# The last tiles of a self attention reordered, with small operations moved between engines

## The diff under test

Only layer 0's self attention and the beginning of its ternary network change. The main loop gives up its last round: seven rounds remain, and the eighth (Z) is written out by hand with A, B_ and C, in new orders on TensorE, ScalarE and VectorE. weigh_cam (the tanh times layer_weight) moves from VectorE to ScalarE, next to cam_gate. The rounding of the network's inputs moves from ScalarE to GpSimd for the first three pairs of tiles (round_x_wide); the fourth stays on ScalarE. The statistics of the first pair are taken one round sooner, and GpSimd takes its rstd after seven of the nine steps of round_weights. Two hunks that only pass names on are cut.

```diff
@@ -346,7 +346,7 @@
         dve.wait_ge(meant, 1)
         nc.vector.reciprocal(inverse[:], m.ffn_mean[:]).then_inc(inverted, 1)
 
-    def round_weights(pool):
+    def round_weights(pool, seven):
         count = [0]
 
         def after(ins):
@@ -354,6 +354,8 @@
             count[0] += 1
             ins.then_inc(stepped, 1)
             pool.wait_ge(stepped, count[0])
+            if count[0] == 7:
+                seven()
 
         pool.wait_ge(inverted, 1)
         for k in range(3):
@@ -1003,6 +1005,14 @@
                                      scale=x_inv[:, t:t + 1])
         r.then_inc(x_rounded, 1)
 
+    def round_x_wide(pool, p):
+        pool.wait_ge(sized, p + 1)
+        wait(pool, ready, p)
+        for e, t in enumerate((2 * p, 2 * p + 1)):
+            r = nc.gpsimd.tensor_scalar(rounded[:, e, :], m.all_xn[:, t, :], x_inv[:, t:t + 1], ROUND,
+                                        ALU.mult, ALU.add)
+        r.then_inc(x_rounded, 1)
+
     def integers(dve, p):
         rows = slice(2 * p, 2 * p + 2)
         dve.wait_ge(x_rounded, p + 1)
@@ -1072,7 +1083,7 @@
     turn_bank = g.bank[3][:, 0:2 * P].rearrange("p (w n) -> p w n", w=2)
     cam_bank = g.bank[4][:, 0:P]
     mix_bank = g.bank[7][:, 0:D].rearrange("p (c n) -> p c n", c=CC)
-    DRAIN = TILES
+    LAST = TILES - 1
 
     def has(t):
         return 0 <= t < TILES
@@ -1159,24 +1170,22 @@
     def tensor(pe):
         project_qk(pe, 0)
         project_v(pe, 0)
-        for i in range(DRAIN):
+        for i in range(LAST):
             if i:
                 turn(pe, i)
             score(pe, i)
-            if has(i + 1):
-                project_qk(pe, i + 1)
+            project_qk(pe, i + 1)
             if has(i - 1):
                 context(pe, i - 1)
             if has(i - 3):
                 mix(pe, i - 3)
-            if has(i + 1):
-                project_v(pe, i + 1)
+            project_v(pe, i + 1)
             if i == 0:
                 prep.sum_rows(pe)
             if i == 2:
                 for k in (2, 3):
                     ln.transpose(pe, k)
-            if has(i - 3) and has(i + 1):
+            if has(i - 3) and i < LAST - 1:
                 output(pe, i - 3)
 
     def softmax_exp(act, w, t, i):
@@ -1200,6 +1209,12 @@
         wait(act, scored[1], t - 1)
         nc.scalar.activation(cam[t % 2][:], cam_bank, ACT.Tanh, scale=m.cam_gate[:]).then_inc(cam_tanh, 1)
 
+    def weigh_cam(act, t):
+        act.wait_ge(cam_tanh, t + 1)
+        if t == 0:
+            act.wait_ge(weighed, 4)
+        nc.scalar.activation(cam[t % 2][:], cam[t % 2][:], ACT.Copy, scale=layer_weight[:]).then_inc(cam_kept, 1)
+
     def keep_mix(act, t):
         act.wait_ge(mixed, t + 1)
         wait(act, out_done, t)
@@ -1220,6 +1235,7 @@
                 softmax_norm(act, 1, i - 2)
             if has(i - 1):
                 cam_gate(act, i - 1)
+                weigh_cam(act, i - 1)
             if i == 2:
                 for k in (2, 3):
                     ln.high(act, k)
@@ -1249,16 +1265,12 @@
         wait(dve, mixed, i - RING + 1)
         nc.vector.tensor_tensor(v[i % RING][:], v_bank, m.v_bias[:], ALU.add).then_inc(v_kept, 1)
 
-    def weigh_cam(dve, t):
-        dve.wait_ge(cam_tanh, t + 1)
-        nc.vector.tensor_scalar(cam[t % 2][:], cam[t % 2][:], layer_weight[:], None, ALU.mult).then_inc(cam_kept, 1)
-
     def add(dve, t):
         dve.wait_ge(out_done, t + 1)
         dve.wait_ge(biased, 2)
         nc.vector.tensor_tensor(m.x[:, t, :], m.x[:, t, :], out_bank, ALU.add).then_inc(added, 1)
 
-    def vector(dve, between):
+    def vector(dve, between, ahead):
         ln.count(dve, TILES - 1)
         dve.wait_ge(g.l0_loaded, 16 * L0_LOADS)
         nc.vector.scalar_tensor_tensor(layer_weight[:], m.cam_w1[:], 0.5, m.cam_w0[:],
@@ -1283,18 +1295,15 @@
             invert(dve, 0, i)
             if has(i - 2):
                 invert(dve, 1, i - 2)
-            if has(i + 1):
-                keep_qk(dve, i + 1)
+            keep_qk(dve, i + 1)
             if i == 1:
                 ln.scale(dve, 3)
-            if has(i - 1):
-                weigh_cam(dve, i - 1)
-            if has(i + 1):
-                keep_v(dve, i + 1)
+            ahead(i)
+            keep_v(dve, i + 1)
             if i == 2:
                 for k in (2, 3):
                     ln.low(dve, k)
-            if has(i - 3) and has(i + 1):
+            if has(i - 3) and i < LAST - 1:
                 add(dve, i - 3)
             between(i)
 
@@ -1561,7 +1571,6 @@
 
     def scalar(act):
         silu(act, 1, 0)
-        inputs.round_x(act, 2)
         for i in range(1, STEPS):
             if has(i - 1):
                 sum_squares(act, i - 1)
@@ -1693,7 +1702,7 @@
         sa = self_attention_steps(nc, g, own, ln, prep)
         tf = ternary_steps(nc, g, own, inputs, prep, sa)
         block = own.enter_context(nc.Block())
-        A, B_, C = TILES, TILES + 1, TILES + 2
+        Z, A, B_, C = TILES - 1, TILES, TILES + 1, TILES + 2
 
         @block.sync
         def _(sp):
@@ -1704,28 +1713,36 @@
             inputs.fill(pool)
             sa.gpsimd(pool)
             nc.clear_and_free_semaphores(over)
-            prep.round_weights(pool)
-            for p in range(3):
-                inputs.rstd(pool, p)
+            prep.round_weights(pool, lambda: inputs.rstd(pool, 0))
+            inputs.round_x_wide(pool, 0)
+            inputs.rstd(pool, 1)
+            inputs.round_x_wide(pool, 1)
+            inputs.rstd(pool, 2)
+            inputs.round_x_wide(pool, 2)
             tf.gpsimd(pool)
 
         @block.tensor
         def _(pe):
             sa.tensor(pe)
+            sa.turn(pe, Z)
+            sa.score(pe, Z)
+            sa.context(pe, Z - 1)
+            sa.output(pe, Z - 4)
+            sa.mix(pe, Z - 3)
             sa.turn(pe, A)
             sa.score(pe, A)
             sa.context(pe, A - 1)
             sa.output(pe, A - 4)
+            sa.score(pe, B_)
+            tf.turn_x(pe, 0)
+            sa.turn(pe, B_)
             sa.mix(pe, A - 3)
-            tf.turn_x(pe, 0)
-            sa.score(pe, B_)
-            sa.turn(pe, B_)
             sa.output(pe, B_ - 4)
             sa.mix(pe, B_ - 3)
+            sa.turn(pe, C)
             tf.gate_up(pe, 0, 0)
-            sa.turn(pe, C)
+            sa.mix(pe, C - 3)
             sa.output(pe, C - 4)
-            sa.mix(pe, C - 3)
             tf.turn_x(pe, 1)
             sa.output(pe, C - 3)
             tf.gate_up(pe, 0, 1)
@@ -1734,18 +1751,25 @@
         @block.scalar
         def _(act):
             sa.scalar(act)
+            sa.keep_turn(act, Z)
+            sa.cam_gate(act, Z - 1)
+            sa.softmax_exp(act, 0, Z, Z)
+            sa.softmax_exp(act, 1, Z - 2, Z)
+            sa.softmax_norm(act, 0, Z)
+            sa.weigh_cam(act, Z - 1)
+            sa.softmax_norm(act, 1, Z - 2)
+            sa.keep_mix(act, Z - 3)
             sa.keep_turn(act, A)
-            inputs.round_x(act, 0)
             sa.cam_gate(act, A - 1)
+            sa.weigh_cam(act, A - 1)
             sa.softmax_exp(act, 1, A - 2, A)
             sa.softmax_norm(act, 1, A - 2)
+            sa.softmax_exp(act, 1, B_ - 2, B_)
             sa.keep_mix(act, A - 3)
+            sa.keep_turn(act, B_)
+            sa.softmax_norm(act, 1, B_ - 2)
             tf.keep_x(act, 0)
-            sa.keep_turn(act, B_)
-            sa.softmax_exp(act, 1, B_ - 2, B_)
-            sa.softmax_norm(act, 1, B_ - 2)
             sa.keep_mix(act, B_ - 3)
-            inputs.round_x(act, 1)
             sa.keep_turn(act, C)
             tf.silu(act, 0, 0)
             sa.keep_mix(act, C - 3)
@@ -1756,40 +1780,51 @@
         @block.vector
         def _(dve):
             def between(i):
-                if i in (5, 6):
-                    p = i - 5
-                    inputs.count(dve, 2 * p)
-                    inputs.count(dve, 2 * p + 1)
-                    inputs.variance(dve, p)
-                if i == A - 1:
+                if i == 4:
+                    inputs.count(dve, 0)
+                    inputs.count(dve, 1)
+                    inputs.variance(dve, 0)
+                if i == 5:
+                    inputs.count(dve, 2)
+                if i == Z - 1:
+                    inputs.largest(dve, 0)
+
+            def ahead(i):
+                if i == Z - 1:
                     inputs.normalise(dve, 0)
-                    inputs.largest(dve, 0)
-
-            sa.vector(dve, between)
+
+            sa.vector(dve, between, ahead)
+            dve.wait_ge(sa.scored[1], Z - 1)
+            sa.softmax_max(dve, 0, Z)
+            sa.softmax_max(dve, 1, Z - 2)
+            inputs.integers(dve, 0)
+            sa.invert(dve, 0, Z)
+            sa.invert(dve, 1, Z - 2)
+            sa.add(dve, Z - 4)
+            inputs.count(dve, Z - 4)
             sa.softmax_max(dve, 1, A - 2)
-            sa.weigh_cam(dve, A - 1)
-            inputs.integers(dve, 0)
+            inputs.variance(dve, 1)
```

(12 more changed lines are left out.)

## What the kernel has to compute

```python
# self attention
attn_scores = einsum('bse,bte->bst', Q, K) * SCALE
base_A = softmax(einsum('bsd,btd->bst', Q_cam, K_cam) * SCALE)
layer_weight = sigmoid(cam_w0[0] + cam_w1[0] * LAYER_DEPTH)
cam_ctx = einsum('bst,btd->bsd', base_A, V_cam)
cam_bias = einsum('bsd,btd->bst', tanh(cam_ctx * cam_gate), K_cam) * (SCALE * layer_weight)
final_attn = softmax(attn_scores + cam_bias)
output = einsum('bst,bte->bse', final_attn, V) @ c_proj_w + c_proj_b
# network
def activation_quant(x):
    s = 127 / clip(max(abs(x), axis=-1), 1e-05, None)
    return clip(round(x * s), -128, 127) / s
def bit_linear(x, w):
    return activation_quant(x) @ weight_quant(w).T      # weights are -1, 0 or 1, times a scale
h = rms_norm(silu(bit_linear(x, w_gate)) * bit_linear(x, w_up), ln_weight)
out = bit_linear(h, w_down)
```

## Baseline

| what | before |
|---|---|
| median of 3 runs | 736.52 us (736.5 to 737.62) |
| the profiled execution | 737.57 us |
| its span | 735.1 us |
| busy, share of the span | TensorE 91%, VectorE 79%, ScalarE 57%, GpSimd 52% |

### One profiled run, no edit

How to read it: one execution, slowest core, us unless ns; L and a number is a source line. 1 busy time by engine, 2 the same in 40 slices (tenths; PEclk the granted TensorE clock), 3 DMA queues, 4 the chain that set the end, 5 groups by cost and what they waited for, 6 DMA issues and landing times. The chain is left out here.

```text
span 735.1 us, 15685 instructions
## 1 busy us (share of the span) xinstructions
PE 667.5 (91%) x5457; PEld 447.1 (61%) x5463; DVE 582.3 (79%) x1151; ACT 421.5 (57%) x1321; POOL 383.5 (52%) x337
## 2 busy tenths in 40 slices
PE   7998899997657799999997999699999999999986
PEld 4675677786325454444435776477767777777743
DVE  4568899776889866576768898988888898889777
ACT  2568778655768412322357885355656565665575
POOL 1502755282346253333696553566666778776411
PEclk9999999999989899999999999999999999999999
DMA  9564000220001024410000000023422121221001
GB/s 225 153 206 190 1 2 2 62 63 1 1 1 51 19 83 111 176 37 2 21 23 1 2 2 1 22 66 102 128 93 65 46 64 49 62 63 27 2 1 58
DMA packets 33589, 41.95 MB, mean 57 GB/s; under 512 B 15088, under 2 KB 23280, under 8 KB 32624
## 3 DMA queue, kind: packets, MB, share of 16 engines
q1 hardware_dynamic: 32288, 39.95, 18.2%
q10 hardware_dynamic: 1232, 1.11, 0.5%
HBM read 40.00 MB, written 1.05 MB: 56 GB/s over the span
## 5 line engine op out<-in xcount | busy, mean ns | idle before, releaser
L2562 POOL TENSOR_TENSOR ra_direct<-ra_direct,ra_crossed 128x512 f32<-128x512 f32 x64 | 81.3, 1271 | 71.2 <-DVE ra_crossed L2740 70.9
L2740 DVE SCALAR_TENSOR_TENSOR ra_crossed<-bank,ra_bias,ra_sin 64x512 f32<-64x512 f32 x128 | 96.0, 750 | 1.9
L1890 POOL TENSOR_TENSOR r_turned<-r_times_a,r_times_b 128x1024 f32<-128x1024 f32 x24 | 56.5, 2352 | 62.6 <-DVE r_times_b L2112 62.6
L853 POOL TENSOR_TENSOR c_probs<-c_probs,c_inverse 128x512 f32<-128x512 f32 x32 | 33.3, 1041 | 56.6 <-DVE c_inverse L880 56.6
L2696 ACT ACTIVATE ra_probs_t<-bank 64x256 f32<-64x256 f32 x64 | 24.2, 378 | 62.7 <-PE bank L2636 62.3
L2704 ACT ACTIVATE ra_probs<-ra_masked,ra_neg_max 128x64 f32<-128x64 f32 x128 | 43.0, 336 | 17.9 <-DVE ra_neg_max L2760 17.6
L2198 POOL TENSOR_TENSOR ra_w_lo<-ra_raw,ra_w_hi 128x768 f16<-128x768 f32 x32 | 52.8, 1649 | 0.0
L817 ACT ACTIVATE c_probs<-bank,c_neg_max 128x128 f32<-128x128 f32 x128 | 45.6, 384 | 11.5 <-DVE c_neg_max L871 11.4
L59 PE MATMUL bank<-xt_hi,ra_w_hi 128*128 128x512 f16 x128 | 49.1, 383 | 0.9 <-PEq L1833 0.9
L59 PE MATMUL bank<-xt_hi,ra_w_lo 128*128 128x512 f16 x128 | 49.0, 382 | 0.0
L59 PE MATMUL bank<-xt_lo,ra_w_hi 128*128 128x512 f16 x128 | 48.8, 381 | 0.0
(11 more groups left out here) (317 smaller groups left out, 2200.1 us busy)
## 6 DMA issues: line engine op xcount, KB each, us to landing
ra_raw<-l_attn_w_dram SPq DMA_DIRECT2D x32, 384.0 KB, 3.0
wq<-l_wq_dram SPq DMA_DIRECT2D x16, 256.0 KB, 3.3
wo<-l_wo_dram SPq DMA_DIRECT2D x16, 256.0 KB, 3.6
wkcq<-l_wkcq_dram SPq DMA_DIRECT2D x16, 192.0 KB, 3.2
ra_wo<-l_attn_wo_dram SPq DMA_DIRECT2D x1, 2048.0 KB, 11.0
wqr<-l_wqr_dram SPq DMA_DIRECT2D x16, 96.0 KB, 2.9
x_res<-x_dram ACTq DMA_DIRECT2D x4, 256.0 KB, 5.3
wkv<-l_wkv_dram SPq DMA_DIRECT2D x16, 64.0 KB, 2.8
```

The costliest lines, as they stand in the source:

```text
L853: nc.gpsimd.tensor_tensor(out=probs[u][:, at, :], in0=probs[u][:, at, :], in1=inverse[u][:, at].unsqueeze(2).broadcast_to([P, HP, L]), op= ...
L1890: nc.gpsimd.tensor_tensor(out=turned[k % 3][:], in0=times_a[k % 2][:], in1=times_b[k % 2][:], op=ALU.add).then_inc(rotated, 1)
L2562: nc.gpsimd.tensor_tensor(out=direct[e][k][:], in0=direct[e][k][:], in1=crossed[k][:], op=ALU.add).then_inc(roped, 1)
L2740: ins = nc.vector.scalar_tensor_tensor(dst[out_lo:out_lo + rows].rearrange("p t (b s) -> p (t b) s", b=2), src[lo:lo + rows], bias[e][lo:l ...
```

## On the chip

Change in run time: -0.32%.

The changed kernel takes 734.06 us (median of 19 runs, 731.52 to 736.8), the kernel before 735.82 us in the same comparison (19 runs, 734.16 to 738.11). The ratio is 0.9968, with a 95% interval of 0.9955 to 0.9981: faster by 0.32%, or 2.35 us (735.82 times 0.0032). That is the distance of the means, 1.4 to 3.3 us by the interval; the two medians lie 1.76 us apart.

What follows compares the result with a forecast made beforehand. Everything later needs the result of layer 0's attention, so time saved there counts at the end. Loop 0.7 plus drain 2.5 gave 3.2 us, taken as 2.7 after returned waits: 733.8 us, range 732.0 to 736.2.

Steps and rivals of the forecast that it cites:

- The loop, cost of weigh_cam on ScalarE: Main loop, i = 3, 4, 5: weigh_cam ahead of keep_mix delays an output projection by 0.35 us each, about +1.0 us.
- The loop, less statistics and one output projection less: Main loop and last round: lighter VectorE statistics (-1.2 us), TensorE 1 us less; last round's maximum 0.7 us sooner.
- The first pair sooner: Loop on VectorE: statistics in earlier rounds, about -1.2 us; the last round takes in 1.9 us of normalise and largest.
- The drain: Last round's maximum to the end of multiply(0, 1): 18.7 us falls to 16.2 us, about -2.5 us.
- VectorE's waits, put at 1.8 us: Drain: waits left to VectorE after the change, 1.8 us, against about 3.3 us of real waits before.
- The longest wait of before, 1.20 us behind ScalarE's rounding: Drain: 1.20 us for the tanh held up behind ScalarE's rounding; that rounding goes to GpSimd, idle there.
- Given back in the network: Start of the network: waits between engines return some gain, third pair still waiting on VectorE; 3.2 us taken as 2.7.
- The strongest way to the other side: Loop and drain: keep_mix's delay feeds back every round and VectorE waits for late scores; about 738.5 us, slower 0.08.
- Its second half: Drain: VectorE, in order, waits for the new orders' late scores; part of the case giving about 738.5 us.

## Afterwards

### Why the prediction was right, and where its parts were not

The change made the kernel faster by 0.32% (ratio 0.9968, 0.9955 to 0.9981), about 2.35 us; forecast were 2.7 us and 733.8 us, measured 734.06 us, with a median of 735.82 us for the kernel before where the forecast had started from 736.52. The direction, the place and the size of the sum hold; that the size fits so closely is in part luck, as the points show. The cause, as the runs show it: the orders of the last tiles. With weigh_cam, the rounding and the first pair's preparation all put back and only the orders kept, the kernel took 733.9 us, ratio 0.9960, and the network's first largest value came 2.78 us sooner than before, measured from GpSimd's first rounding of the weights (2.54 us in the full change). Of the 2.78 us, 2.51 are there at the last round's softmax maximum and 0.80 come in the drain up to the network's second multiply; 0.53 are given back behind it. With the orders put back and the rest kept it took 737.2 us, ratio 1.0013, no gain at all.

What the orders do: the round ahead of the last one loses an output projection on TensorE, and on VectorE an add, one tile's statistics and a variance. It took 5.97 us before and takes 3.44 us with the orders alone. The work that it lost is done in the drain, in place of waits: there VectorE was busy 13.85 of 18.70 us before and is busy 15.01 of 17.90 us with the orders alone. In the full change the same round also loses the other tile's statistics, but takes in the first pair's normalising and largest value, and takes 4.43 us. In the drain tile 7's tanh no longer stands behind a rounding on ScalarE, and its score on TensorE no longer behind transposes that waited 1.47 us. Tile 7's second softmax follows 6.00 us after the start of the last round with the orders alone (6.03 in the full change) and not 7.63. Which engine's list carries how much of this was not tried one by one: the split by stage is read from rows.

Point by point:

- The loop, cost of weigh_cam on ScalarE: forecast +1.0 us over three rounds, since it delays keep_mix. The trace has 1.24 us over the three rounds from 3 to 6, so this is right. Missed was the other side: 1.24 us are gained in the rounds from 1 to 3. There weigh_cam on VectorE had stood ahead of keep_v and the splitting of the next inputs, and took up to 1.75 us beside GpSimd's rounding of the weights. With weigh_cam alone back on VectorE the kernel took 732.81 us, the same within the interval, and the last round's maximum came 0.27 us later.
- The loop, less statistics and one output projection less: forecast was a gain of 0.7 us at the last round's maximum, it is 1.63 us. The term that was missing is the 1.24 us of the point above; without it the loop would have gained 0.38 us (21.63 us from the fourth round's maximum to the last round's before, 21.25 after), about half of the forecast. The 0.7 us was also no sum of its terms: 1.0 us lost, 1.2 us gained, 1 us less on TensorE and 1.9 us more on VectorE add up to no gain when taken one behind the other.
- The first pair sooner: it was counted among the gains of the loop. Put late again, alone, the kernel took 732.77 us, and the first largest value came 0.48 us sooner. The step failed: with normalise and 1.18 us of largest ahead of it, the last round's maximum comes 1.0 us later, while the later place had a wait to lie in.
- The drain: forecast -2.5 us, measured -1.45 us (from the last round's maximum to the end of the second multiply 18.7 us before, 17.25 after). The mis-sized term is VectorE's waits, put at 1.8 us. They are 2.55 us (0.63 for the rounding, 1.14 and 0.17 for scores, 0.61 for an exponential). That is 0.75 us of the 1.05 us that the drain missed by; the rest is VectorE's busy time, 13.04 us where the terms of the forecast give 12.7. The longest wait of before, 1.20 us behind ScalarE's rounding, is gone as forecast, but the move to GpSimd was not what the drain needed: with the rounding back on ScalarE behind the tanh, tile 7's second maximum comes after 6.13 us, and with the rounding on GpSimd but the old orders after 7.77 us, 0.86 of it by a slower TensorE. In the new orders the move is worth 0.53 us by the trace; the timing of that run (734.21 us, ratio 0.9982, 0.9957 to 1.0007) can't tell it from nothing.
- Given back in the network: 0.5 us was allowed for waits, and 0.54 us is what the trace shows (3.08 us at the second multiply, 2.54 us at the first largest value). The forecast looked for it at VectorE and the third pair; it lay at GpSimd, whose product of tile 0 starts 1.28 us behind the multiply instead of 0.77, since a reciprocal root and a memset are still ahead of it. With the memset moved ahead this stretch fell from 3.87 to 3.37 us, as it should.
- The strongest way to the other side, a delay of keep_mix fed back in every round, was seen only at its size of 0.4 us a round, and other rounds made up for it. Its second half came true in part: VectorE waits 1.31 us in the drain for the new orders' scores, where it waited 0.31 us before.

So two misses nearly cancel: the loop gained 0.9 us more than forecast and the drain 1.05 us less, and within them the first pair's part had the wrong sign. A sum that fits is no proof of its terms. The run with the orders put back has two losses that the kernel before doesn't have: a stretch at a slower TensorE clock (0.86 us), and the third pair's rounding ahead of GpSimd's product of tile 0, which starts 1.43 us later behind the multiply. Both were read from the rows of one execution, so what the moved operations are worth in the old order stays open; the run with the orders alone doesn't depend on it.

### What to carry to other kernels

When a software pipeline drains, look at each engine's list for work that the longest chain doesn't need (an output of an older tile, statistics, a rounding that waits) and put it behind what the chain needs: here that alone gave 2.78 us, most of it (2.51 us) in the one round that was made lighter, and moving operations to other engines without it gave nothing that could be measured (ratio 1.0013, 0.9996 to 1.0031). An operation that moves to another engine also gets new followers: in the old order the moved rounding held back GpSimd's next product by 1.43 us. An operation started early is not free if it stands ahead of the chain's next step on its engine; a later place where the engine waits anyway can be better. Lay two traces on each other at a row behind the last load that varies, and split the difference by stage: a span's difference of 6.1 us held 2.54 us of the change.

### What the hardware showed that was not expected

A small operation of VectorE can take as long as what GpSimd has running. weigh_cam (128x128, float32) took 0.28 us at its shortest and 1.75 or 1.27 us beside GpSimd's rounding of the weights. Before the change the one of 1.75 us runs from 151.60 to 153.35 us and GpSimd's instruction from 151.29 to 153.27; the one of 1.27 us ends at 163.40 and GpSimd's at 163.32. The 2-wide scales beside the memset did the same (0.58 us instead of 0.22). The Trainium skill says in "SBUF — State Buffer", section "SBUF: two separate sides", that the pair of ports which the two engines share "is an **exclusive lock**, not a bandwidth split", and that the instruction which starts first holds it to its end; on VectorE's side it names only some kinds of instruction. The trace agrees: VectorE's instruction starts second, and the two ends lie 0.08 us apart both times. Nearby VectorE instructions that read a bank, such as the softmax maximum of 0.28 us, kept their length in the same rounds.

TensorE's clock fell to 0.52, about the lower of its levels (1.2 of 2.4 GHz), for 3.5 us in the drain of the run with the orders put back. In the 2.7 us before that it had been busy 0.67 us. The change itself kept 1.00 from 168.1 to 189.1 us, through a stretch of 3.9 us with 2.28 us busy. But the kernel before kept 1.00 as well, behind a stretch of 2.7 us (176.40 to 179.10) in which TensorE was busy 0.69 us. The Trainium skill, "TensorE: Matmul & The Clock Gate", section "What's actually happening", ties the level to how busy the engine has lately been. The rows agree in that the fall came behind an idle stretch; they don't show why one such stretch brought it and the other didn't. The price is measured: the next score and context took 0.86 us longer. That these orders bring it in every execution is not shown.
